# Cross-attention and FFN on one core: the FFN's inner layer built from s on 128 partitions instead of spread by TensorE, with new buffers and orders

## The chip, the cores and the metric

The kernel runs on one core of a Trainium2 chip (the profile counts five engines: PE is TensorE, DVE is VectorE, ACT is ScalarE, POOL is GpSimd, SP is the engine that issues most DMAs). The metric is the device time of one execution in microseconds (us), as the median of several runs. One further execution was profiled; its trace is what the rows below come from.

## What is computed

The input `x` is 4 batches of 2048 rows of 512 numbers, and each batch has a context of 77 rows. The layer is a cross-attention with 16 heads of 32 dimensions, followed by a small FFN, both with a layer norm ahead and a residual behind:

```python
x = x + attention(layernorm(x), ctx, ctx, mask, Wq, Wk, Wv, Wo)
# the FFN on layernorm(x):
s = x @ Win + bin_                      # 512 -> M = 64
h = relu(s[..., None] * W1 + b1)        # each of the 64 units has INNER = 16 inner ones
g = einsum('btmh,mh->btm', h, W2) + b2  # back to 64
out = g @ Wout + bout                   # 64 -> 512
```

The products of the attention and of the FFN's outer layers are made in three passes: each operand is split into two float16 parts (a high one and the rest), and high x high, high x low and low x high are added up in PSUM. The inner product `g` is a float32 multiplication.

## The kernel before, in words

The 8192 rows are 16 groups of 512 rows; a group is 4 tiles of 128 rows. The program is a software pipeline: in step i the parts AHEAD (layer norm of x, group i+2), FRONT (queries, group i+1), SOFT (logits, softmax, first two tiles of probabilities times values, group i), BACK (the other two tiles, second layer norm, `s`, group i-1) and FFN (the rest of the FFN, group i-2) run side by side. Steps -2 to 0 fill the pipeline (`fill_step`), 1 to 13 are whole (`loop_step`), 14 to 17 drain it (`drain_step`). Each engine has its own hand-written order of these parts for each of the three kinds of step, in the functions of those names; semaphores tie the engines together. There is no scheduler: what stands behind a waiting instruction on its engine waits with it.

PSUM has two banks `tr_banks`, two `mm_banks` and four `lg_banks` (two halves of logits at a time). `Ring` gives the turns of a pair of banks out in the order of `TR_ORDER` and `MM_ORDER`; a user waits until the bank's last content has been read.

What matters for the change, with the lines of the profile:

- Queries (`q`, L1626): 12 multiplications of 512 columns for each of 4 chunks; ACT copies a chunk to float16 (`q_part`, L951) and DVE the rest (`q_low`, L1301). Chunks alternate between the two `tr_banks`.
- Logits (`logits`, L1658, L1665): 8 halves in a step. Half k may start when DVE has taken half k-2 out of its banks (`maxima`, L1312 and L1316), and DVE may write half k when POOL has finished half k-4 (`p_low`, L736).
- Layer norms: DVE counts (`x_statistics`, `residual`, `h_means`), POOL makes the factors (`front_rstd`, `back_rstd`), ACT applies them (`x_normal`, L916; `h_normal`, L937) and makes the high part (`x_part`, L926; `h_part`, L947), POOL the low part (`x_low`, `h_low`), and SP turns the parts by a transposing DMA (`turn_x`, `turn_h`). `x_parts` and `h_parts` hold two tiles each, so tile t+2 waits for the transpose of tile t.
- FFN: `ffn_in` (L1713) makes `s` in 12 multiplications of 64 columns, two at a time on the two halves of the array's columns. ACT (`s_part`, L975) and DVE (`s_low`, L1367 and L1370) bring it to SBUF as two float16 parts on 128 partitions, `s_parts`. `ffn_pre` (L1721), 8 times, multiplies it with a matrix of ones, `spread`, which lays 8 units of `s` out over 128 partitions, 16 inner places each; ACT (`relus`, L985) applies W1, b1 and relu; `ffn_g` (L1730) multiplies 4 of these at a time with `w2_blocks` of 32 columns, on the four column groups of the array. `g_copy` (L990) and `g_low` (L1374) split `g` into float16 parts, `ffn_out` (L1740) makes each tile's output in 2 multiplications (both parts of `Wout` lie on the partitions of one operand), and `output` (L1382) adds it to the residual, which `store` writes out. `ffn_in` and the first four chunks run at the end of a step, the other four, `ffn_g` and the outputs in the next.

Of the kernel before, what the change touches and what calls it, by code (L numbers as in the profile page):

```python
# [39 lines left out]
P = 128  # L40
# [17 lines left out]
MJ = M // J  # L58
# [4 lines left out]
IN_SLOTS = 4  # L63
# [11 lines left out]
TR_SETUP = [("ctxT", c) for c in range(C)] + [("inner", 0), ("inner", 1)] + [(w, c) for w in ("wkT", "wqT") for c in range(C)]  # L75
TR_ORDER = {
    FILL: (
        (FRONT, "q", 0), (FRONT, "q", 1), (FRONT, "q", 2), (LATE, "wvT", 0), (LATE, "wvT", 1), (LATE, "wvT", 2),
        (LATE, "wvT", 3), (FRONT, "q", 3), (LATE, "woT", 0), (LATE, "woT", 1), (LATE, "woT", 2), (LATE, "woT", 3),
    ),  # L80
    LOOP: (
        (FFN, "pre", 4), (FFN, "pre", 5), (FFN, "pre", 6), (FFN, "pre", 7), (FRONT, "q", 0), (FRONT, "q", 1),
        (FRONT, "q", 2), (FRONT, "q", 3), (BACK, "pre", 0), (BACK, "pre", 1), (BACK, "pre", 2), (BACK, "pre", 3),
    ),
    DRAIN: (
        (FFN, "pre", 4), (FFN, "pre", 5), (FFN, "pre", 6), (FFN, "pre", 7), (FRONT, "q", 0), (FRONT, "q", 1),
        (FRONT, "q", 2), (FRONT, "q", 3), (BACK, "pre", 0), (BACK, "pre", 1), (BACK, "pre", 2), (BACK, "pre", 3),
    ),
}
# [142 lines left out]
def build(nc, x, ctx_in, mask, Wq, Wk, Wv, Wo, Win, bin_, W1, b1, W2, b2, Wout, bout, out):  # L232
    stack = ExitStack()
    with stack:
# [15 lines left out]
        win = sb("win", [P, 2, C, M], F16)  # L250
# [11 lines left out]
        units = sb("units", [P, MJ], F32)  # L262
        w2_blocks = sb("w2_blocks", [P, J, DK], F32)
        bin_col = sb("bin_col", [M, 1], F32)
        bin16 = sb("bin16", [M, 1], F32)
        b2_col = sb("b2_col", [P, 1], F32)
        wout = sb("wout", [P, D], F16)
# [7 lines left out]
        h_space = sb("h_space", [P, 2, 2 * D], F32)  # L275
        x_parts = sb("x_parts", [P, 2, 2, D], F16)
# [7 lines left out]
        s_parts = sb("s_parts", [P, ROWS], F16)  # L284
        inner = sb("inner", [P, IN_SLOTS, ROWS], F32)
# [14 lines left out]
        h_parts = h_space[:, 1, :].bitcast(F16).rearrange("p (t a d) -> p t a d", t=2, a=2)  # L300
        v_all = h_space[0:KEYS, :, :].rearrange("k a n -> k (a n)").bitcast(F16).rearrange(
# [8 lines left out]
        ctxT = inner[:, 0:C, 0:B * KEYS]  # L310
# [94 lines left out]
        def _(sp):  # L405
# [1523 lines left out]
```

## Time and profile before

| what | value |
|---|---|
| median of three runs | 879.2 us (878.3 to 879.46) |
| the profiled execution, its own time | 880.34 us |
| its span, first to last instruction | 878.5 us |
| mean granted clock of TensorE | 0.931 |
| PE / DVE / ACT / POOL busy | 752.8 / 625.4 / 515.9 / 619.6 us |

The span is cut into 40 slices on the profile's page; PE is busy in nine tenths or more of most slices between the fill and the drain, where a step takes some 47 us. A line of the timeline shows instructions of one kind in a row: their start, how long they took from the first start to the last end, their engine and line, the operand tiles and their shapes, how many they are, and, in brackets, the idle time of the engine before them and what ended it. Matmuls overlap, so the distance between two starts tells more of what PE was taken up with than the length does. In a line of the windows the times of each engine are busy times in that stretch, and PEclk is the granted clock of TensorE, 1.00 for 2.4 GHz and 0.50 for 1.2 GHz.

### The profile page before, as it was taken

What the parts mean: (1) busy time and instruction counts of PE and PEld (TensorE: products, weight loads), DVE (VectorE), ACT (ScalarE), POOL (GpSimd) and SP (SyncE); (2) the same over time, 40 slices, a digit from 0 to 9 for tenths busy, and PEclk for the clock granted to TensorE, in tenths of its full rate; (3) what the DMA queues carried; (4) which work ended last, traced back from release to release, by engine and by line L of the source; (5) the groups of instructions that cost most, each with busy time, mean ns of one, the idle gap of its engine ahead of it and who ended that gap; (6) DMA issues with size and microseconds to landing.
All of it is one profiled execution on the core that took longest, in us unless ns stands there. A gap on an engine that the chain in (4) does not pass through costs nothing.

```text
span 878.5 us, 17231 instructions
## 1 busy us (share of the span) xinstructions
PE 752.8 (86%) x6482; PEld 352.6 (40%) x6482; DVE 625.4 (71%) x1134; ACT 515.9 (59%) x833; POOL 619.6 (71%) x627
## 2 busy tenths in 40 slices
PE   6777759898989898999989898989898998979455
PEld 4433425353534444443435353534344443424121
DVE  2236468787878787887878787878888787787322
ACT  2425434848384766757474948385765758473513
POOL 6115396969697886979796969697796979595720
PEclk9889969899999999999989999989999998999877
DMA  8523454594849595777668584959486866565511
GB/s 331 149 53 80 87 119 86 113 203 108 205 81 210 109 190 111 179 147 169 132 134 193 114 187 103 218 91 202 99 184 143 183 119 120 85 132 85 132 49 72
DMA packets 329676, 120.95 MB, mean 138 GB/s; under 512 B 317295, under 2 KB 317959, under 8 KB 329595
## 3 DMA queue, kind: packets, MB, share of 16 engines
q1 hardware_dynamic: 329019, 119.22, 62.9%
q8 instruction: 51, 0.84, 0.4%
q10 hardware_dynamic: 576, 0.64, 0.2%
q14 instruction: 30, 0.25, 0.1%
HBM read 22.77 MB, written 16.78 MB: 45 GB/s over the span
## 4 chain that ended last, share of the span: by engine, by line
PE 48%; DVE 13%; ACT 12%; POOL 11%; issue 8%; DMA 6%; SPq 1%; POOLq 0%; ACTq 0%; DVEq 0%
PE mm_banks L1626 11%; PE tr_banks L1626 11%; PE mm_banks L1730 5%; PE mm_banks L1684 5%; PE lg_banks L1665 4%; ACT inner L985 3%; PE mm_banks L1740 3%; DMA xT<-x_parts 3%; PE lg_banks L1658 3%; POOL xr L713 2%; POOL h_space L703 2%; ACT x_normed L916 2%; PE tr_banks L1721 2%; DVE stats L1348 2%; DVE xr L1345 2%
## 5 line engine op out<-in xcount | busy, mean ns | idle before, releaser
L1626 PE MATMUL tr_banks<-xT,wqT 128*128 128x512 f16 x768 | 182.7, 390 | 11.9 <-DMA xT<-x_parts 9.3
L736 POOL TENSOR_TENSOR p_parts<-probs,p_parts 128x616 f16<-128x616 f32 x128 | 171.9, 1357 | 26.0 <-ACT p_parts L965 25.8
L1626 PE MATMUL mm_banks<-woT,aT 128*128 128x512 f16 x768 | 171.1, 379 | 6.7 <-issue 4.5
L730 POOL TENSOR_TENSOR probs<-probs,row_inv 128x616 f32<-128x616 f32 x128 | 154.6, 1217 | 5.0
L957 ACT ACTIVATE probs<-probs 128x616 f32<-128x616 f32 x128 | 91.1, 712 | 64.2 <-DVE probs L1316 63.7
L1316 DVE TENSOR_TENSOR probs<-lg_banks,row_max 128x616 f32<-128x616 f32 x128 | 102.4, 800 | 34.7 <-POOL p_parts L736 24.5
L1312 DVE TENSOR_REDUCE row_max<-lg_banks 128x8 f32<-128x616 f32 x128 | 99.8, 779 | 29.0 <-PE lg_banks L1665 29.0
L1626 PEld LDWEIGHTS tr_banks<-xT,wqT 128*128 128x128 f16 x768 | 74.0, 100 | 114.5 <-issue 35.2
L937 ACT ACTIVATE h_space<-xr,shift,rstd 128x512 f32<-128x512 f32 x64 | 48.9, 805 | 115.8 <-POOL shift L693 115.8
L1326 DVE TENSOR_REDUCE row_sum<-probs 128x8 f32<-128x616 f32 x128 | 98.1, 786 | 21.1 <-ACT probs L957 19.6
L1626 PEld LDWEIGHTS mm_banks<-woT,aT 128*128 128x128 f16 x768 | 72.9, 98 | 99.8 <-issue 14.6
L698 POOL TENSOR_TENSOR x_parts<-x_normed,x_parts 128x512 f16<-128x512 f32 x64 | 74.0, 1158 | 47.1 <-ACT x_parts L926 47.1
L965 ACT ACTIVATE p_parts<-probs 128x616 f16<-128x616 f32 x128 | 89.6, 714 | 29.4 <-POOL probs L730 29.1
L1721 PE MATMUL tr_banks<-s_parts,spread 128*128 128x512 f16 x128 | 54.4, 464 | 54.7 <-DVE s_parts L1370 44.0
L985 ACT ACTIVATE inner<-tr_banks,inner_cols,w_div 128x512 f32<-128x512 f32 x128 | 92.6, 775 | 8.5 <-PE tr_banks L1721 8.5
L713 POOL TENSOR_TENSOR xr<-xr,bout_rows 128x512 f32<-128x512 f32 x64 | 80.1, 1271 | 13.0 <-ACT h_space L937 13.0
L689 POOL TENSOR_TENSOR rstd<-var_eps,neg_half 128x2 f32<-128x2 f32 x32 | 22.5, 703 | 94.5 <-DVE var_eps L1359 94.4
L1684 PE MATMUL mm_banks<-pT,v_now 128*32 128x256 f16 x2304 | 73.3, 283 | 10.2 <-DMA pT<-p_parts 10.2
L1665 PE MATMUL lg_banks<-k_blocks,qT 64*128 64x154 f16 x1536 | 81.4, 243 | 0.0
L703 POOL TENSOR_TENSOR h_space<-h_space 128x512 f16<-128x512 f32 x64 | 73.2, 1161 | 6.4 <-ACT h_space L947 6.3
L1730 PE MATMUL mm_banks<-inner,w_blocks 128*32 128x512 f32 x256 | 71.3, 678 | 2.1 <-ACT inner L985 2.0
L916 ACT ACTIVATE x_normed<-xr,shift,rstd 128x512 f32<-128x512 f32 x64 | 51.1, 805 | 35.9 <-POOL shift L683 34.0
(92 smaller groups left out, 977.8 us busy)
## 6 DMA issues: line engine op xcount, KB each, us to landing
xr<-in_x SPq DMA_DIRECT2D x32, 512.0 KB, 5.1
out_x<-xr SPq DMA_DIRECT2D x32, 512.0 KB, 3.1
v_now<-v_blocks SPq DMA_DIRECT2D x6, 384.0 KB, 5.4
pT<-p_parts SPq DMA_TRANSPOSE x128, 3.7
k_blocks<-kT_all SPq DMA_DIRECT2D x64, 19.2 KB, 3.0
pT<-in_L_xattn_Wk SPq DMA_DIRECT2D x1, 1024.0 KB, 9.0
wq_raw<-in_L_xattn_Wq SPq DMA_DIRECT2D x1, 1024.0 KB, 12.9
qT<-in_L_xattn_Wv SPq DMA_DIRECT2D x1, 1024.0 KB, 15.0
```

What stands on the lines that cost most here:

```text
L713: pool.tensor_tensor(h, h, bout_rows[:, :], ALU.add).then_inc(bout_added, 1)
L730: pool.tensor_tensor(block_of(k), block_of(k), inv, ALU.mult).then_inc(probs_ready, 1)
L736: pool.tensor_tensor(p_parts[:, k % PS, 1, 0:2 * LW], probs[:, k % 4, :], p_parts[:, k % PS, 0, 0:2 * LW], ALU.subtract).then_inc(p_lowere ...
L957: act.activation(probs[:, k % 4, :], probs[:, k % 4, :], ACT.Exp, scale=DK ** -0.5 / W_SCALE)\
L985: tr.read(act.activation(inner[:, j % IN_SLOTS, :], tr.bank(step, "pre", j), ACT.Relu, bias=inner_cols[:, 1, j:j + 1], scale=w1_div[:, j:j ...
L1312: dve.tensor_reduce(top, logits, AX.X, ALU.max).then_inc(max_done, 1)
L1316: dve.tensor_tensor(probs_of(k), logits, top.unsqueeze(3).broadcast_to([P, 2, HC, KEYS]), ALU.subtract)\
L1326: dve.tensor_reduce(row_sum[:, u, :], probs[:, k % 4, :].rearrange("p (h k) -> p h k", k=KEYS), AX.X, ALU.add).then_inc(sum_done, 1)
L1626: last = pe.matmul(bank, stationary(a, c), moving(b, c), start=(n == 0), stop=(n == len(passes) - 1))
L1665: last = pe.matmul(lg_banks[:, k % 2, b, 2 * KEYS * n:2 * KEYS * (n + 1)], qT[dims, g.parity, qp, c, rows], k_blocks[dims, buffer, kp, c, ...
L1684: last = pe.matmul(bank[rows, cols], v_now[:, buffer, CUTS.index(cut), DK * (2 * b + vp):DK * (2 * b + vp + 1)], pT[:, pair, b, pp, n, :], ...
L1730: last = pe.matmul(mm.bank(step, "g", 0)[group:group + DK, :], w2_blocks[:, j, :], inner[:, j % IN_SLOTS, :], start=(j < 4), stop=(j >= 4))
```

## The change

- `s` twice: `win` has its 64 columns twice, so `ffn_in` makes the same `s` on partitions 0 to 63 and 64 to 127, in three passes, 12 multiplications of 128 columns. `s_part`, `s_low`, `ffn_pre` and `spread` go. A relu of chunk j reads `s` from PSUM and takes the column j of W1 for the lower partitions and J+j for the upper ones as its scale.
- `w2_blocks` are diagonals of 64 columns: `ffn_g` multiplies all 8 chunks at once, after the last relu, even ones on the lower half of the array's columns and odd ones on the upper; `g` then lies in two halves, which `ffn_out` adds by having `Wout` twice on the partitions, and so needs three passes (3 multiplications a tile).
- One of the two `tr_banks` is for queries alone (`q_bank`), the other for `s` and then `g` of a group (`ffn_bank`); each query chunk waits until the last one was read.
- `x_parts` and `h_parts` hold four tiles. `inner` has eight chunks (four of them in the room of `wq_raw`).
- The weights of the FFN are loaded straight to their places; W1, b1 and W2 are no longer turned on PE, and the 16 DMAs that laid out `Wout` go.
- All five engines have new orders.

```diff
-        spread = sb("spread", [P, J, P], F16)
-        w2_blocks = sb("w2_blocks", [P, J, DK], F32)
+        w2_blocks = sb("w2_blocks", [P, J, M], F32)
...
-        x_parts = sb("x_parts", [P, 2, 2, D], F16)
+        x_parts = sb("x_parts", [P, T, 2, D], F16)
...
+        q_bank, ffn_bank = tr_banks[:, 0, :], tr_banks[:, 1, :]
...
             def x_part(step, t):
                 g = step.group(2)
-                if t >= 2:
-                    act.wait_ge(x_turned[t - 2], 16 * (g.n + 1))
-                elif not step.first(-2):
-                    act.wait_ge(x_turned[t + 2], 16 * g.n)
+                if not step.first(-2):
+                    act.wait_ge(x_turned[t], 16 * g.n)
...
+            def relus(step, j):
+                g = step.group(-1 if j < EARLY else -2)
+                if j == 0:
+                    act.wait_ge(s_ready, g.n + 1)
+                act.activation(inner[j], ffn_bank, ACT.Relu, bias=inner_bias[:, j:j + 1], scale=w1_div[:, j:j + 1])\
+                    .then_inc(relu_done, 1)
...
-                tr.wait_free(pe, step, "q", o)
-                three_passes(tr.bank(step, "q", o), lambda a, c: wqT[:, a, c, P * o:P * (o + 1)],
-                             lambda b, c: xT[:, :, b, c, :], C).then_inc(tr_ready, 1)
+                if not (step.first(-1) and o == 0):
+                    pe.wait_ge(q_read, C * step.group(1).n + o)
+                three_passes(q_bank, lambda a, c: wqT[:, a, c, P * o:P * (o + 1)],
+                             lambda b, c: xT[:, :, b, c, :], C).then_inc(q_ready, 1)
...
+                else:
+                    pe.wait_ge(g_read, step.group(-1).n)
+                three_passes(ffn_bank, lambda a, c: win[:, a, c, :, :].rearrange("p a m -> p (a m)"),
+                             lambda b, c: hT[:, :, b, c, :], C).then_inc(s_ready, 1)
+
+            def ffn_g(step):
+                pe.wait_ge(relu_done, J * step.group(-2).n + J)
+                for j in range(J):
+                    last = pe.matmul(ffn_bank[M * (j % 2):M * (j % 2 + 1), :], w2_blocks[:, j, :], inner[j], start=(j < 2),
+                                     stop=(j >= J - 2))
+                last.then_inc(g_ready, 1)
...
-                for part in range(2):
-                    last = pe.matmul(mm.bank(step, "out", t), gT[:, part, P * t:P * (t + 1)], wout[:, :],
-                                     start=(part == 0), stop=(part == 1))
-                last.then_inc(mm_ready, 1)
+                three_passes(mm.bank(step, "out", t), lambda a, c: gT[:, a, P * t:P * (t + 1)],
+                             lambda b, c: wout[:, b, :], 1).then_inc(mm_ready, 1)
```

On SP the fill loses the 16 DMAs of `place_wout`, and in every kind of step the four `turn_x` now stand together ahead of `turn_h` of tiles 0 and 1 (before, `turn_h` of tile 0 stood ahead of `turn_x` of tile 3). On POOL `front_rstd` now stands between `h_low` of tiles 2 and 3, and the four `x_low` stand together ahead of `back_rstd` of tiles 0 and 1. In the fill, the last query chunk of step 0 moves behind `wo` (the output projection).

PE at the end of a whole step. Before: the last 24 multiplications of the attention's output, `s`, two pairs of spreading multiplications with a half of logits behind each (the second half belongs to the next step), and the first four chunks of `g`:

```order
L1626 MATMUL mm_banks<-woT,aT 128x512 x24
L1713 MATMUL mm_banks<-hT,win 64x512 x12
L1721 MATMUL tr_banks<-s_parts,spread 128x512 x2
L1658 MATMUL lg_banks<-mask_bias,ident 128x308 x2
L1665 MATMUL lg_banks<-k_blocks,qT 128x154 x12
L1721 MATMUL tr_banks<-s_parts,spread 128x512 x2
L1658 MATMUL lg_banks<-mask_bias,ident 128x308 x2
L1665 MATMUL lg_banks<-k_blocks,qT 128x154 x12
L1730 MATMUL mm_banks<-inner,w_blocks 32x512 x4
```

And now, from the same 24 on: `s` (in `tr_banks`), the next step's first two halves of logits and first query chunk, and then all eight chunks of `g`:

```order
L1505 MATMUL mm_banks<-woT,aT 128x512 x24
L1505 MATMUL tr_banks<-hT,win 128x512 x12
L1537 MATMUL lg_banks<-mask_bias,ident 128x308 x2
L1544 MATMUL lg_banks<-k_blocks,qT 128x154 x12
L1537 MATMUL lg_banks<-mask_bias,ident 128x308 x2
L1544 MATMUL lg_banks<-k_blocks,qT 128x154 x12
L1505 MATMUL tr_banks<-xT,wqT 128x512 x12
L1592 MATMUL tr_banks<-inner_low,w_blocks 64x512 x4
L1592 MATMUL tr_banks<-wq_raw,w_blocks 64x512 x4
```

The spreading multiplications are gone, `g` has moved from two places to one behind the first query chunk, and nothing of the FFN is left for PE between `s` and `g`.

ACT at the same place. Before, from the copy of `s` on (`x_normed` and `x_parts` are the first layer norm, `h_space` the second, `inner` the relus, `probs` an exponential, `p_parts` the copies of probabilities):

```order
L975 ACTIVATE s_parts<-mm_banks,bin 64x512
L916 ACTIVATE x_normed<-xr,shift,rstd 128x512
L926 ACTIVATE x_parts<-x_normed 128x512
L937 ACTIVATE h_space<-xr,shift,rstd 128x512 x2
L985 ACTIVATE inner<-tr_banks,inner_cols,w_div 128x512 x2
L926 ACTIVATE x_parts<-x_normed 128x512
L947 ACTIVATE h_space<-h_space 128x512
L985 ACTIVATE inner<-tr_banks,inner_cols,w_div 128x512 x2
L947 ACTIVATE h_space<-h_space 128x512
L957 ACTIVATE probs<-probs 128x616
L965 ACTIVATE p_parts<-probs 128x616
```

And now, from the first relu, which waits for `s`, to the copy of `g` (`inner_low` and `wq_raw` hold the relus' results):

```order
L903 ACTIVATE inner_low<-tr_banks,inner_bias,w_div 128x512 x2
L865 ACTIVATE h_space<-xr,shift,rstd 128x512 x2
L873 ACTIVATE h_space<-h_space 128x512
L903 ACTIVATE inner_low<-tr_banks,inner_bias,w_div 128x512
L873 ACTIVATE h_space<-h_space 128x512
L903 ACTIVATE inner_low<-tr_banks,inner_bias,w_div 128x512
L903 ACTIVATE wq_raw<-tr_banks,inner_bias,w_div 128x512
L891 ACTIVATE p_parts<-probs 128x616 x2
L903 ACTIVATE wq_raw<-tr_banks,inner_bias,w_div 128x512 x3
L883 ACTIVATE probs<-probs 128x616 x2
L891 ACTIVATE p_parts<-probs 128x616
L908 ACTIVATE gT<-tr_banks,b_col 128x512
```

All eight relus now stand behind `s`, with the second layer norm of two tiles (2 + 1 + 1 rows of `h_space`) and two copies of probabilities among them, and the copy of `g` stands behind two exponentials.

DVE where the second pair of tiles gets its residual (`xr` from `mm_banks`) and its statistics. Before, from the statistics of x on:

```order
L1283 BN_STATS stats<-xr 128x6 x2
L1345 SCALAR_TENSOR_TENSOR xr<-mm_banks,xr 128x512
L1348 BN_STATS stats<-xr 128x6
L1345 SCALAR_TENSOR_TENSOR xr<-mm_banks,xr 128x512
L1348 BN_STATS stats<-xr 128x6
L1301 TENSOR_TENSOR qT<-tr_banks,qT 128x512
L1357 BN_AGGR mean_var<-stats 128x2 x2
L1359 TENSOR_SCALAR var_eps<-mean_var 128x2
L1360 TENSOR_SCALAR minus_mean<-mean_var 128x2
```

And now, from the first residual on:

```order
L1242 SCALAR_TENSOR_TENSOR xr<-mm_banks,xr 128x512
L1245 BN_STATS stats<-xr 128x6
L1198 TENSOR_TENSOR qT<-tr_banks,qT 128x512
L1242 SCALAR_TENSOR_TENSOR xr<-mm_banks,xr 128x512
L1245 BN_STATS stats<-xr 128x6
L1180 BN_STATS stats<-xr 128x6 x2
L1254 BN_AGGR mean_var<-stats 128x2 x2
L1256 TENSOR_SCALAR var_eps<-mean_var 128x2
L1257 TENSOR_SCALAR minus_mean<-mean_var 128x2
```

The two statistics of x (from `xr`, twice, one row) have moved from ahead of the residuals to between them and the means of the second layer norm.

## Rows read from the trace of the kernel before

**Rows 1.** Busy time and share of the span by engine, from the page.

```profile
PE 752.8 (86%) x6482; PEld 352.6 (40%) x6482; DVE 625.4 (71%) x1134; ACT 515.9 (59%) x833; POOL 619.6 (71%) x627
```

**Rows 2.** Windows: us, PE, PEld, DVE, ACT, POOL busy, PEclk, DMA; one step, then twelve.

```profile
357.82:404.58 46.76, 42.83 (x399) 19.84 (x400) 38.23 (x70) 30.87 (x51) 37.91 (x38) 1.00 0.75 159
...
sum 566.19, PE 522.20 PEld 242.37 DVE 458.68 ACT 371.31 POOL 454.33; mean PE 43.52 PEld 20.20 DVE 38.22 ACT 30.94 POOL 37.86
```

**Rows 3.** Timeline of PE: start us, us, line, operation, idle before it in brackets.

```profile
360.35 2.76 PE L1626 MATMUL tr_banks<-xT,wqT 128*128 128x512 f16 x12
362.95 1.03 PE L1740 MATMUL mm_banks<-wout,gT 128*128 128x512 f16 x4
363.81 0.44 PE L1658 MATMUL lg_banks<-mask_bias,ident 128*128 128x308 bf16 x2
...
364.69 0.60 PE L1740 MATMUL mm_banks<-wout,gT 128*128 128x512 f16 x2
...
369.14 2.15 PE L1684 MATMUL mm_banks<-pT,v_now 128*32 128x256 f16 x72
...
392.00 1.49 PE L1713 MATMUL mm_banks<-hT,win 128*64 128x512 f16 x12
396.32 0.39 PE L1721 MATMUL tr_banks<-s_parts,spread 128*128 128x512 f16 x1 [2.84 <-DVE s_parts L1370]
...
407.11 2.76 PE L1626 MATMUL tr_banks<-xT,wqT 128*128 128x512 f16 x12
```

**Rows 4.** Timeline of ACT in the same step.

```profile
395.86 1.51 ACT L937 ACTIVATE h_space<-xr,shift,rstd 128x512 f32<-128x512 f32 x2
397.26 1.44 ACT L985 ACTIVATE inner<-tr_banks,inner_cols,w_div 128x512 f32<-128x512 f32 x2
398.59 0.63 ACT L926 ACTIVATE x_parts<-x_normed 128x512 f16<-128x512 f32 x1
399.11 0.63 ACT L947 ACTIVATE h_space<-h_space 128x512 f16<-128x512 f32 x1
399.63 1.45 ACT L985 ACTIVATE inner<-tr_banks,inner_cols,w_div 128x512 f32<-128x512 f32 x2
...
402.08 0.72 ACT L965 ACTIVATE p_parts<-probs 128x616 f16<-128x616 f32 x1
402.69 1.45 ACT L985 ACTIVATE inner<-tr_banks,inner_cols,w_div 128x512 f32<-128x512 f32 x2
```

**Rows 5.** Timeline of PE: f32 multiplications, in the drain and in the setup.

```profile
740.99 1.16 PE L1730 MATMUL mm_banks<-inner,w_blocks 128*32 128x512 f32 x8
...
37.29 13.93 PE L1618 MATMUL mm_banks<-aT,inner 128*77 128x512 f32 x32 [0.89 <-ACT aT L889]
```

**Rows 6.** Timeline of DVE in the step, and two groups of instructions by line.

```profile
364.87 0.79 DVE L1312 TENSOR_REDUCE row_max<-lg_banks 128x8 f32<-128x616 f32 x1
...
366.48 1.28 DVE L1382 SCALAR_TENSOR_TENSOR xr<-mm_banks,xr 128x512 f32<-128x512 f32 x2
...
L990 ACT ACTIVATE gT<-mm_banks,b_col 128x512 f16<-128x512 f32 x16 | 11.0, 686 | 2.3 <-PE mm_banks L1730 2.3
L1374 DVE SCALAR_TENSOR_TENSOR gT<-mm_banks,b_col,gT 128x512 f16<-128x512 f32 x16 | 11.9, 745 | 20.5 <-ACT gT L990 20.2
```

**Rows 7.** Windows around a fall of the clock; then PE's timeline of the drain.

```profile
346.70:350.30 3.60, 0.54 (x4) 0.12 (x3) 3.35 (x9) 3.60 (x7) 2.87 (x4) 1.00 0.63 143
350.70:354.00 3.30, 3.30 (x30) 1.80 (x28) 1.90 (x3) 3.30 (x6) 3.30 (x4) 0.50 0.35 79
...
833.82 4.03 PE L1684 MATMUL mm_banks<-pT,v_now 128*32 128x256 f16 x72 [3.97 <-DMA pT<-p_parts]
```

**Rows 8.** Timeline of PE: the last group's s, and queries of two early steps.

```profile
854.97 2.77 PE L1713 MATMUL mm_banks<-hT,win 128*64 128x512 f16 x12 [8.86 <-DMA hT<-h_space]
...
81.61 4.12 PE L1626 MATMUL tr_banks<-xT,wqT 128*128 128x512 f16 x12 [3.63 <-DMA xT<-x_parts]
...
123.21 5.28 PE L1626 MATMUL tr_banks<-xT,wqT 128*128 128x512 f16 x12 [5.02 <-DMA xT<-x_parts]
```

More of the change, by code:

```diff
@@ L71 @@
 LOOPED = 4 * (GROUPS // 4 - 1)
[L75 to L89, printed above, removed]
+TR_SETUP = [(w, c) for w in ("ctxT", "wkT", "wqT", "wvT", "woT") for c in range(C)]
 MM_SETUP = [("k", c) for c in range(C)]
@@ L759, in fill_step @@
                     divide(step, 5)
+                if ahead:
+                    x_low(step, 3)
+                if soft:
                     back_rstd(step, 0)
@@ L864, in _ @@
                         SETUP, "ctxT", c)
-            for n in range(2):
-                tr.wait_ready(act, SETUP, "inner", n)
-                cols = inner_cols[:, 2 * n:2 + n, :].rearrange("p w j -> p (w j)")
-                tr.read(act.activation(cols, tr.bank(SETUP, "inner", n)[:, 0:(2 - n) * J], ACT.Copy),
-                        SETUP, "inner", n)
             def wk_copies(step):
@@ L887, in wv_copy @@
             def wv_copy(step, c):
-                tr.wait_ready(act, step, "wvT", c)
-                tr.read(act.activation(wvT[:, c, :], tr.bank(step, "wvT", c), ACT.Copy), step, "wvT", c)
+                tr.wait_ready(act, SETUP, "wvT", c)
+                tr.read(act.activation(wvT[:, c, :], tr.bank(SETUP, "wvT", c), ACT.Copy), SETUP, "wvT", c)
             def v_copy(step, b):
@@ L1009, in fill_step @@
                     exps(step, 2)
+                if late:
+                    key_parts(step)
+                    wq_parts(step)
+                if soft:
+                    p_part(step, 1)
                     exps(step, 3)
@@ L1140, in loop_step @@
                     relus(step, 1)
-                if ahead:
-                    x_part(step, 3)
                 if soft:
+                    h_normal(step, 0)
+                    h_normal(step, 1)
                     h_part(step, 0)
@@ L1195, in drain_step @@
                     h_normal(step, 2)
-                    h_part(step, 2)
-                    h_normal(step, 3)
                 if front:
@@ L1200, in drain_step @@
                 if back:
+                    h_part(step, 2)
+                    h_normal(step, 3)
                     h_part(step, 3)
@@ L1487, in loop_step @@
                 if soft:
-                    a_low(step, 0, 1)
+                    a_low(step, 0, 0)
                 if ahead:
@@ L1645, in logits @@
                 if k < 2:
-                    for c in (2 * k, 2 * k + 1):
-                        tr.wait_read(pe, step.before(), "q", c)
+                    pe.wait_ge(q_read, C * g.n + 2 * k + 2)
                 buffer = step.v % 4 // 2
@@ L1756, in fill_step @@
                     logits(step, 1)
+                if late:
+                    late_values(step)
+                if soft:
                     logits(step, 2)
@@ L1760, in fill_step @@
                     q(step, 0)
+                if late:
+                    late_wo(step)
                 if soft:
@@ L1883, in drain_step @@
                     pv(step, 0, 1)
+                    logits(step, 6)
                 if front:
@@ L1890, in drain_step @@
                     ffn_out(step, 1)
-                if front:
-                    q(step, 3)
+                if soft:
+                    logits(step, 7)
                 if ffn:
```

825 lines of the change are left out of this document (330 added, 495 removed).

## The prediction, made before the changed kernel was run

> **What bounds the kernel now.** I read the page first: PE is busy 86% of the span and the other three at most 71% [rows 1]. Then windows over single steps: twelve steps from 168 to 735 us take 566.19 us, 47.18 each, of which PE is busy 43.52 and DVE and POOL some 38; a step in which the granted clock stayed at 1.00 takes 46.76 [rows 2]. So a step is PE's row of work plus PE's waits, and the change must be counted there. PE's timeline of a step shows one wait that matters: after `s` PE stands 2.84 us until ACT and DVE have brought `s` to SBUF [rows 3]. After it, the spreading multiplications and the two halves of `g` go at the pace of ACT's relus.
>
> **The FFN's share of a step, before.** From the start of `s` (392.00) to the first query chunk behind `g` (407.11) pass 15.11 us [rows 3]. Three halves of logits lie in it, each 0.88 (363.81 to 364.69), so 12.47 belong to the FFN: `s`, the wait, spreading, `g` and the gaps. The outputs are 8 multiplications at 0.215 (four in 0.86, 362.95 to 363.81): 1.72. Together 14.19.
>
> **The same after the change, one item at a time.**
> - `s`: 12 multiplications of 128 columns, like a query chunk, which takes 2.60 (360.35 to 362.95) [rows 3].
> - Outputs: 12 instead of 8, at 0.215: 2.58.
> - Wait for the relus. `ffn_g` now waits for the eighth relu, and on ACT there stand, from `s` on, 8 relus, 4 activations of the second layer norm and 2 copies of probabilities. From start to start two relus take 1.33 (397.26 to 398.59), two of `h_normal` 1.40, one of `h_part` 0.52, a copy 0.61 [rows 4]. The sum is 8 x 0.665 + 1.40 + 2 x 0.52 + 2 x 0.61 = 8.98, and with the last one's own end (+0.13) and 0.2 for the semaphore 9.3 us from the end of `s`. PE has only two halves of logits and one query chunk in between, 2 x 0.88 + 2.60 = 4.36. PE stands 4.94 us. This takes the place of the 2.84 that go, and of the gaps among the spreading multiplications.
> - `g`: 8 float32 multiplications, in pairs on the two halves of the columns. No row shows float32 on 64 columns. A float32 multiplication runs as two passes; 32 such passes in sequence took 13.93, so 0.87 a multiplication, and four on four column groups together took at most 1.16 (8 passes) [rows 5]. Bounds: 2 x 1.16 = 2.3 if it cost no more than now without the waits, 8 x 0.87 = 7.0 if nothing paired. The nearest row is `s` itself, 64 columns on two halves: 12 in 1.49, as six would take alone [rows 3]. So pairs: 4 x 0.87 = 3.5.
> - The sum: 2.60 + 9.3 + 3.5 - 4.36 + 2.58 = 13.62 against 14.19. PE's own step falls by 0.57, from 46.76 to 46.2.
>
> The Trainium skill speaks against the price of `g` ("TensorE: Matmul & The Clock Gate", Part 3, measured speedup): three column tiles gave 2.38 times, not 3. By that share a pair would give 1.6 times, `g` 4.4 us instead of 3.5, and the forecast would be 14 us higher; here the row of `s` shows the full factor of two, so I stay with it.
>
> **What follows behind `g`.** `ffn_g` used to be split, its first half early in the step; now everything of the FFN hangs on one late end. From the end of `g`, ACT copies (0.69), DVE makes the low part (0.75) and takes half 2 of the logits out (1.61, 364.87 to 366.48) [rows 6], 3.05 and two or three semaphores; meanwhile PE has two halves of logits and two outputs, 1.76 + 1.29 = 3.05. Half 4 of the logits waits for DVE: 0.3. Then two outputs on DVE (1.2) and half 3 (1.61) stand against 0.88 + 1.29 on PE: half 5 waits 0.6. Bounds: 0, if DVE runs ahead, to 2, if the second pair's `a_low`, which stand behind the means of x, also hold up `wo`. I take 0.9: step 47.1.
>
> **The clock.** In the trace the granted clock falls from 1.00 to 0.50 (1.2 GHz) once in most steps, just after PE's wait: from 346.70 to 350.30 PE was busy 0.54 of 3.60, and from 350.70 to 354.00 the clock was 0.50 [rows 7]. Work at that clock takes twice as long (72 multiplications 4.03 against 2.15) [rows 3, 7]. Before, that stretch holds little but spreading multiplications at ACT's pace, and its cost is in the mean: 47.18 - 46.76 = 0.42. Now a wait of some five us stands right ahead of 3.5 us of dense float32. Bounds: 0 if the clock holds, 3.5 if all of `g` runs at 0.50; a stretch of 3.3 at half speed loses 1.7 of work, and I take 1.2, since part of it falls into the wait. Step 48.3, 1.1 above the 47.18 of before. Thirteen whole steps: **+15 us**.
>
> **What lies beside other work, and the rest.**
> - ACT loses `s_part`, DVE `s_low`, both in the wait that goes. Both of them and POOL stay under 40 us of a 48 us step.
> - Four buffers of `x_parts`: queries waited 3.63 and 5.02 us for transposes in two early steps [rows 8]; these may go, up to -8.6. The loop has no such wait worth a term: there `turn_x` of tile 3 lands during PE's wait for the relus, and if it is late it eats from that.
> - One bank for queries: in step -1 the four chunks stand in a row and each waits for two copies like those of `g` (0.69 + 0.75): +4.4. Together with the line above -4.
> - SP loses 16 DMAs in step 0; `h_normal` of step 0 waits for DMAs that are now later. Covered by PE's fill, nothing; without that cover some 2 us.
> - Drain: in the last three steps no query or logits fill the wait for the relus. The last `s` ran at the low clock (2.77 for 12 in pairs [rows 8]; 12 singles 5.2, +2.4); then 8 relus and `g` (5.5 + 3.5 to 7.0) take the place of some 12.7, and three-pass outputs add 0.9. Altogether +3.
>
> 880.34 (the profiled execution) + 15 - 4 + 3 = 894. Its time is 1.1 above the median of the runs, so the forecast for the median is **893 us**, own range 884 to 906.
>
> **Rivals.**
> 1. *The clock holds: faster.* The place is PE's wait ahead of `g`. The query chunk stands in its middle, and its transposes may land late, so that the wait falls in two short pieces; the work at 1.00 that follows then loses nothing. With that the step is 46.2 to 47.1, 13 x (-1.0 to -0.1) - 1 - 1.1: 865 to 877, middle 871. For it: the step at clock 1.00 exists [rows 2], with a wait of 2.84. Against: both pieces together are twice that. It decides by whether the granted clock over `g` is 1.00.
> 2. *The second layer norm is late.* `h_means` of the second pair now stands behind two statistics of x (DVE), and `front_rstd` between `h_low` 2 and 3 (POOL), so the transposed h of tile 3 comes some 2.5 us later than now, against a margin of a few us ahead of `ffn_in`. If `ffn_in` waits 1.5 a step: +20, 912. For it: the same chain held the last `s` for 8.86 [rows 8], though with no other work to cover it. It decides at a PE wait on hT in whole steps.
> 3. *Pairs of 64 columns do not overlap in float32*: +3.5 in each of 16 groups, 949. Against: [rows 5] show that float32 does overlap on column groups.
>
> That the change does not do what it says I leave out: the orders show it on each engine.
>
> **Chances.** Forecast 0.55, rival 1 0.25, rival 2 0.13, rival 3 0.07. The range 866 to 914 leaves out rival 3, the low end of 1 and part of 2, some 0.2. A difference of 0.2% (1.8 us) is about what runs of this kernel can tell. Of rival 1 the part without an early DVE (877) is near no change, 0.08; faster 0.18, slower 0.74.
>
> **What would show it.** PE idle ahead of L1592 of about 5 us a step with ACT's relu (L903) as its releaser; `g` as 16 passes in 3.5 us at clock 1.00 and more at 0.50; a step of 48.3; small waits of PE on DVE's `probs` behind `g`. I am wrong if a step is under 47.2, if PE's idle time ahead of `g` is under 3.5 us, if `g` at full clock takes 7, or if PE's greatest wait is one on hT or xT.

## The result, and the profile after

The changed kernel takes **882.55 us** (median of 11 runs, 879.7 to 887.9) against 879.04 for the kernel before, run beside it: ratio 1.0056, 95% interval 1.0035 to 1.0078. A control of the same kernel beside the experiments gave 883.61 and 1.0052 (1.0034 to 1.0069). So it is slower, as forecast, by a third of the forecast's 1.6%. The execution that was profiled first is the longest of its runs, 887.94; the control's profiled execution took 883.16. I read both.

The page of the changed kernel, first execution (against [rows 1]):

```profile
PE 744.9 (84%) x6416; PEld 354.3 (40%) x6416; DVE 608.7 (69%) x1097; ACT 519.4 (59%) x816; POOL 615.2 (69%) x621
```

PE lost 8 us of work and the kernel became slower: the waits grew. PE's groups by line, same execution (busy, mean, idle time ahead, who ended it):

```profile
L1505 PE MATMUL tr_banks<-xT,wqT 128*128 128x512 f16 x768 | 199.4, 415 | 51.3 <-DMA xT<-x_parts 45.3 <-DVE qT L1198 4.5 <-DVE woT L1152 1.5
L1505 PE MATMUL tr_banks<-hT,win 128*128 128x512 f16 x192 | 46.6, 394 | 10.3 <-DMA hT<-h_space 10.3
L1592 PE MATMUL tr_banks<-inner_low,w_blocks 128*64 128x512 f32 x128 | 39.7, 751 | 27.3 <-ACT wq_raw L903 27.3
```

The greatest wait is on the transposes of x ahead of queries, the second on the eighth relu ahead of `g`. A step of it, PE's timeline:

```profile
541.12 2.75 PE L1505 MATMUL tr_banks<-hT,win 128*128 128x512 f16 x12
...
548.05 4.44 PE L1505 MATMUL tr_banks<-xT,wqT 128*128 128x512 f16 x12 [2.52 <-DMA xT<-x_parts]
553.55 1.94 PE L1592 MATMUL tr_banks<-inner_low,w_blocks 128*64 128x512 f32 x8 [1.06 <-ACT wq_raw L903]
555.32 1.89 PE L1592 MATMUL tr_banks<-wq_raw,w_blocks 128*64 128x512 f32 x8
557.14 0.45 PE L1537 MATMUL lg_banks<-mask_bias,ident 128*128 128x308 bf16 x2
...
563.20 0.44 PE L1537 MATMUL lg_banks<-mask_bias,ident 128*128 128x308 bf16 x2 [0.45 <-DVE probs L1213]
...
583.63 5.34 PE L1505 MATMUL mm_banks<-woT,aT 128*128 128x512 f16 x24 [0.38 <-issue]
588.81 2.75 PE L1505 MATMUL tr_banks<-hT,win 128*128 128x512 f16 x12
```

`s` starts at 541.12 and `g` at 553.55, 12.4 us later; that distance is 12.44 in nine of the twelve whole steps. `q(0)` waits 2.52 for xT and takes 4.44 instead of 2.75: the low level of the clock lies on it, as windows over PE's wait, that stretch and `g` show (PEclk is the third number from the end; 0.50 is 1.2 GHz):

```profile
544.90:548.00 3.10, 0.63 (x13) 0.39 (x12) 2.12 (x4) 2.72 (x5) 3.02 (x4) 1.00 0.75 139
548.95:552.35 3.40, 3.40 (x9) 0.96 (x7) 0.00 (x0) 3.40 (x7) 3.40 (x4) 0.50 0.23 44
553.55:557.14 3.59, 3.58 (x16) 1.06 (x17) 3.37 (x6) 2.04 (x3) 3.51 (x5) 1.00 1.04 198
```

`g` takes 3.59 (553.55 to 557.14). ACT in the same stretch:

```profile
543.91 1.45 ACT L903 ACTIVATE inner_low<-tr_banks,inner_bias,w_div 128x512 f32<-128x512 f32 x2
545.73 1.52 ACT L865 ACTIVATE h_space<-xr,shift,rstd 128x512 f32<-128x512 f32 x2 [0.38 <-POOL shift L638]
547.16 0.61 ACT L873 ACTIVATE h_space<-h_space 128x512 f16<-128x512 f32 x1
...
550.19 1.31 ACT L891 ACTIVATE p_parts<-probs 128x616 f16<-128x616 f32 x2
551.40 2.10 ACT L903 ACTIVATE wq_raw<-tr_banks,inner_bias,w_div 128x512 f32<-128x512 f32 x3
```

ACT is never idle from the first relu to the last but for 0.38. Windows of the control: the two long steps, a common one, and the sum of the twelve:

```profile
341.91:391.91 50.00, 44.48 (x394) 20.71 (x393) 37.53 (x67) 31.36 (x50) 37.85 (x39) 0.93 0.73 141
391.91:441.17 49.26, 43.13 (x393) 20.41 (x393) 37.32 (x67) 31.35 (x50) 37.84 (x39) 0.97 0.66 148
...
584.44:632.16 47.72, 43.26 (x393) 20.44 (x393) 37.33 (x67) 31.34 (x50) 37.85 (x39) 0.96 0.73 152
...
sum 577.00, PE 519.58 PEld 245.76 DVE 447.44 ACT 376.41 POOL 454.58; mean PE 43.30 PEld 20.48 DVE 37.29 ACT 31.37 POOL 37.88
```

Ten of its twelve steps last 47.7 to 48.1, with a low stretch in each; in the two long ones the low clock or a late `q(0)` reaches `g`. In the first execution three steps are longer than 48.5. Of the 4.8 us between the two profiled executions 2.1 lie in the twelve steps and 2.0 in the fill; the other runs have no trace.

**Where the time went.** The span, cut at the starts of `s` (they can be read off PE's timeline; before, the first is at 155.85, the thirteenth at 722.36, the last at 854.97):

| part | forecast | first execution | control |
|---|---|---|---|
| fill, to the first `s` | -4 | -2.9 | -4.9 |
| twelve whole steps | 12 x 1.1 = +13.2 | 579.1 - 566.5 = +12.6 | 577.0 - 566.5 = +10.5 |
| the three steps of the drain | +1.1 (as a thirteenth whole step) | -4.3 | -4.9 |
| from the last `s` to the end | +3 | +2.2 | +2.1 |
| sum | +13 (+14 in the forecast, which took +15 for the thirteen steps) | +7.6 | +2.8 |

### The profile page after: what moved, and what is told of

It is laid out like the page before. It is cut to its first block, busy times and chain, and to the rows that moved or that the text cites. A ratio compares the mean times of both kernels' runs of the same rounds, so it can differ in the third digit from the quotient of the medians.

```text
span 886.2 us, 16835 instructions
## 1 busy us (share of the span) xinstructions
PE 744.9 (84%) x6416; PEld 354.3 (40%) x6416; DVE 608.7 (69%) x1097; ACT 519.4 (59%) x816; POOL 615.2 (69%) x621
## 4 chain that ended last, share of the span: by engine, by line
PE 52%; DVE 14%; ACT 13%; POOL 9%; issue 6%; DMA 5%; SPq 1%; POOLq 0%; DVEq 0%; ACTq 0%
PE mm_banks L1505 16%; PE tr_banks L1505 14%; PE tr_banks L1592 7%; PE mm_banks L1563 7%; ACT wq_raw L903 3%; ACT inner_low L903 2%; DVE row_max L1209 2%; ACT p_parts L891 2%; DMA pT<-p_parts 2%; DVE xr L1270 2%; PE lg_banks L1544 2%; PE mm_banks L1497 2%; POOL p_parts L681 2%; DMA xT<-x_parts 2%; DVE probs L1213 2%
## 5 line engine op out<-in xcount | busy, mean ns | idle before, releaser
L1505 PE MATMUL tr_banks<-xT,wqT 128*128 128x512 f16 x768 | 199.4, 415 | 51.3 <-DMA xT<-x_parts 45.3
L883 ACT ACTIVATE probs<-probs 128x616 f32<-128x616 f32 x128 | 90.6, 708 | 47.8 <-DVE probs L1213 47.8
L877 ACT ACTIVATE qT<-tr_banks 128x512 f16<-128x512 f32 x64 | 37.8, 590 | 124.1 <-PE tr_banks L1505 124.1
L1544 PE MATMUL lg_banks<-k_blocks,qT 64*128 64x154 f16 x1536 | 74.6, 229 | 0.0
L1537 PE MATMUL lg_banks<-mask_bias,ident 128*128 128x308 bf16 x256 | 56.6, 302 | 18.5 <-DVE probs L1213 13.1
L1563 PE MATMUL mm_banks<-pT,v_now 128*32 128x256 f16 x2304 | 68.8, 273 | 3.2 <-DMA pT<-p_parts 3.2
L1242 DVE SCALAR_TENSOR_TENSOR xr<-mm_banks,xr 128x512 f32<-128x512 f32 x64 | 44.0, 687 | 37.8 <-PE mm_banks L1505 37.8
## 6 DMA issues: line engine op xcount, KB each, us to landing
wq_raw<-in_L_xattn_Wq SPq DMA_DIRECT2D x1, 1024.0 KB, 12.6
```

Of the source, the lines that this page charges most:

```text
L883: act.activation(probs[:, k % 4, :], probs[:, k % 4, :], ACT.Exp, scale=DK ** -0.5 / W_SCALE)\
L1505: last = pe.matmul(bank, stationary(a, c), moving(b, c), start=(n == 0), stop=(n == len(passes) - 1))
L1544: last = pe.matmul(lg_banks[:, k % 2, b, 2 * KEYS * n:2 * KEYS * (n + 1)], qT[dims, g.parity, qp, c, rows], k_blocks[dims, buffer, kp, c, ...
L1563: last = pe.matmul(bank[rows, cols], v_now[:, buffer, CUTS.index(cut), DK * (2 * b + vp):DK * (2 * b + vp + 1)], pT[:, pair, b, pp, n, :], ...
```

## The experiments

Theory **T**: a whole step is set by ACT's row from `s` to the eighth relu; the low stretch of the clock falls on `q(0)` and the waits around it, which that row hides, and so costs little. Rival **X**: the wait for the transposes of x, with `q(0)` in front of `g`, sets it. Rival **C**: the clock over `g` sets the loss, as the prediction's clock term had it.

### 1. The layer norm out of the relus' row

```diff
 # ACT, end of a step; the same move on POOL (h_low, add_bout) and SP (turn_h)
-    h_normal(step, 0); h_normal(step, 1); h_part(step, 0); ... h_part(step, 1)
 # ACT, next step, behind p_part(step, 3)
+    h_normal(step.before(), 0); h_normal(step.before(), 1)
+    h_part(step.before(), 0); h_part(step.before(), 1)
```

> The changed kernel with one move: the second layer norm of tiles 0 and 1 (two normalisations, two copies, their low parts, their transposes) is taken out from between the relus and put 30 us later into the next step, where ACT and POOL are idle. Theory T (the length of ACT's row from s to the eighth relu sets when g starts, always 12.44 us after the start of s): ACT's row gets shorter by 1.40 + 2 x 0.52 = 2.4, g starts at +10.0, and 12 steps are shorter by about 2.4: 882.6 - 29 = 853, if the parts of the probabilities and the transposes of x keep up; where q(0), which waits for the transposes of x, ends at +9.6 it is just out of the way. Rival X (the transposes of x and q(0) in front of g are the wait): g stays near +12 and the time stays at 880 to 885. Rival C (the clock takes it back, the low stretch falling on g instead of q(0)): g starts at +10 but takes 5.2 instead of 3.6 in most steps, the gain is some 0.8 a step, 873.

Measured: 884.19, ratio 1.0071 (1.0045 to 1.0097). No gain. PE's timeline of two steps:

```profile
451.28 2.75 PE L1521 MATMUL tr_banks<-xT,wqT 128*128 128x512 f16 x12 [2.56 <-DMA xT<-x_parts]
453.96 1.94 PE L1608 MATMUL tr_banks<-inner_low,w_blocks 128*64 128x512 f32 x8
...
484.94 5.34 PE L1521 MATMUL mm_banks<-woT,aT 128*128 128x512 f16 x24 [1.28 <-issue]
...
544.55 4.44 PE L1521 MATMUL tr_banks<-xT,wqT 128*128 128x512 f16 x12 [2.49 <-DMA xT<-x_parts]
548.91 1.94 PE L1608 MATMUL tr_banks<-inner_low,w_blocks 128*64 128x512 f32 x8
```

`g` no longer waits for a relu, but for `q(0)`, and `q(0)` is at the low clock in all steps but one. In that one (`s` at 444.30) `g` starts at +9.66 and the step takes 45.8. In the others it starts at +11.3 to +13.1. The time is rival X's number (880 to 885), and with ACT's row shortened `q(0)` is what `g` waits for, as X has it. What makes `q(0)` late is mostly the clock: in the step at 444.30 it waits 2.56 for xT, takes 2.75 and is in time; in the three steps behind that one it waits 2.49 to 2.62, takes 4.38 to 4.44 and is not. That ACT's row sets the step of the changed kernel, and the clock on `q(0)` the step of this one, is what experiments 2 to 7 put to the test: T was half the answer, and C had the right cause in the wrong place.

The move has a price, too. Of the 2.8 us by which `g` comes earlier in the step at 444.30, the step keeps 1.9 (45.8 against 47.7), since PE then stands 1.28 ahead of `wo` and not 0.38. That wait is 1.0 to 1.3 in most steps with the moved layer norm (in experiments 6 and 7 as well) and some 0.4 without it; what causes it was not tried.

### 2. `g` ahead of `q(0)`

```diff
+    ffn_g(step)
     q(step, 0)
-    ffn_g(step)
```

> The changed kernel with one swap on PE in the whole steps: g stands ahead of q(0). T: the eighth relu comes when it came, g starts at +12.44 still, PE waits 2.6 more for it, and q(0) then adds its 2.6 behind; of that some 1 us is taken from the small waits behind g (0.45 on DVE's probabilities, 0.5 to 0.9 on their transposes). +1.6 to +2.6 in 13 steps: 903 to 916. X: with q(0) and its wait of 2.5 us gone from the front, g starts earlier than +12 and the time does not rise: 875 to 885. C has no say but for the clock: a wait of 7 us in one piece, and g at the low clock in most steps, would add 1.7 a step to T's number, 925 to 938.

Measured: 925.87, ratio 1.0549 (1.0522 to 1.0576). X falls as the cause in the changed kernel: with `q(0)` out of the way `g` still starts at +12.42. The time lies in the range in which the clock on `g` is added to T's number (925 to 938). PE's timeline:

```profile
528.03 3.27 PE L1592 MATMUL tr_banks<-inner_low,w_blocks 128*64 128x512 f32 x8 [7.99 <-ACT wq_raw L903]
531.14 1.88 PE L1592 MATMUL tr_banks<-wq_raw,w_blocks 128*64 128x512 f32 x8
532.96 2.76 PE L1505 MATMUL tr_banks<-xT,wqT 128*128 128x512 f16 x12
```

After 8 us without work `g` takes 4.93 (528.03 to 532.96) instead of 3.59, and the granted clock in its first part is 0.59 on the mean of a window:

```profile
528.00:531.40 3.40, 3.37 (x10) 1.11 (x12) 3.18 (x6) 2.04 (x3) 3.32 (x5) 0.59 1.57 208
```

`q(0)` in front had been a shield for it.

### 3. All relus right behind `s`

```diff
 # ACT, end of a step
-    relus 0, 1; h_normal 0, 1; h_part 0; relu 2; h_part 1; relu 3
+    relus 0 to 7; h_normal 0, 1; h_part 0, 1
 # ACT, next step: relus 4 to 7 go, g_copy ahead of exps(step, 1); DVE: g_low ahead of sums(step, 0)
```

> The changed kernel with ACT's order changed: all eight relus stand right behind s, and the layer norm and the two copies of probabilities behind them; the copy of g moves ahead of the second exponential and DVE's low part of g ahead of the sums. T: the eighth relu ends 5.5 us after s, so g waits for q(0) alone and starts at about +9.8; but the copies of probabilities come 2 us later, POOL's low parts and the first half's maxima behind them, so the halves of logits behind g wait about 1.5 to 2 for DVE: a gain of 0.8 to 1.5 a step, 863 to 872. X: g stays near +12, and the later copies make it slower: 885 to 910. C: g starts at +9.8 and takes 5.2: no gain, 880 to 890.

Measured: 917.54, ratio 1.0454 (1.0427 to 1.0482): no theory's number. `g` starts at +9.6 to +12.8, yet most steps take 50.3 to 50.6 (50.8 on the mean). Timeline of POOL in one step (`s` at 661.02):

```profile
670.04 2.49 POOL L658 TENSOR_TENSOR xr<-xr,bout_rows 128x512 f32<-128x512 f32 x2 [3.28 <-ACT h_space L865]
672.49 2.28 POOL L648 TENSOR_TENSOR h_space<-h_space 128x512 f16<-128x512 f32 x2
674.71 2.67 POOL L681 TENSOR_TENSOR p_parts<-probs,p_parts 128x616 f16<-128x616 f32 x2
```

And of DVE, a little later:

```profile
676.11 0.80 DVE L1203 TENSOR_TENSOR probs<-lg_banks,row_max 128x616 f32<-128x616 f32 x1 [9.16 <-POOL p_parts L681]
```

I had priced ACT's copies of probabilities (2 us later) and not what stands ahead of their low parts in POOL's queue: the additions and low parts for the layer norm. So the layer norm, 3.5 us later on ACT, kept POOL idle for 3.28 and brought DVE's first half of logits to +15.1 instead of +11.8. Over the whole run PE's waits for DVE's `probs` grew from 13.1 us (first execution of the changed kernel) to 47.4, which is as much as this order lost. In experiment 1 the layer norm leaves POOL's row too; another order on POOL was not tried.

### 4. The waits of PE filled

```diff
+    filler(step, 9)     # wqT x woT into the bank of out 0
     q(step, 0)
+    filler(step, 10)
     ffn_g(step)
```

> The changed kernel with idle multiplications put into PE's waits of every whole step: 9 (2.0 us) ahead of q(0) and 10 (2.2 us) between q(0) and g, into a bank that the outputs overwrite. They compute nothing that is used. T: they fit into the two waits of 2.5 and 2.8 us, so nothing moves but the clock; the low stretch after the wait goes, and since it falls on q(0) or the wait in most steps, only 0.1 to 0.5 a step comes back: 876 to 882, with the runs closer together than 879.7 to 887.9. C (the prediction's clock term of 1.2 a step): 882.6 - 13 x 1.2 = 867. If the clock still falls with the waits filled, it is not the wait that lets it fall: 882 to 890.

Measured: 883.81, ratio 1.0073 (1.005 to 1.0097). Window over the twelve whole steps:

```profile
152.56:727.95 575.39, 549.25 (x4933) 262.33 (x4933) 446.30 (x804) 375.50 (x589) 454.43 (x457) 1.00 0.74 149
```

PE's timeline in one of them (`s` at 632.46):

```profile
639.39 2.75 PE L1505 MATMUL tr_banks<-xT,wqT 128*128 128x512 f16 x12 [0.47 <-DMA xT<-x_parts]
641.98 2.32 PE L1592 MATMUL mm_banks<-woT,wqT 128*128 128x512 f16 x10
644.87 1.94 PE L1597 MATMUL tr_banks<-inner_low,w_blocks 128*64 128x512 f32 x8 [0.57 <-ACT wq_raw L903]
```

The granted clock is 1.00 over all twelve steps, `q(0)` takes 2.75, and `g` starts at +12.41 here, as in the common step without the idle multiplications: 47.95 a step on the mean, against 48.08 in the control and 48.26 in the first execution. A clock held at its upper level brings 0.1 to 0.3 us a step in this kernel, not 1.2, and C (867) falls here.

That is net of what the idle multiplications cost: where xT lands late, the ten stand between `q(0)` and `g`, which then starts at up to +13.0; five of the twelve steps take 48.1 to 48.6, and the time is 1.8 above T's range. The most that the low stretches can cost is the distance of the two means from 47.7, which a step takes with the low stretch on `q(0)` (control) and without one (47.67 here): 0.4 in the control, 0.6 in the first execution.

### 5. The control

> The changed kernel once more, unedited, beside the others on one chip, and for the profile of a second execution. Its first profiled execution was the longest of its runs (887.9). T: in this one the low stretch of the clock falls on q(0) or on the wait in nearly all whole steps, g starts at +12.44 in them and a step is 47.7, not 48.3: a time of 880 to 884. If steps are 48.3 again, the prediction's clock term stands and the profiled execution was no exception.

Measured: 883.61, in T's range, with the windows shown above: 48.08 a step, between the expectation's two values, and 47.8 without the two long ones. The low stretch reaches `g` in two steps here and in three of the first execution.

### 6 and 7. Both moves together

Experiment 1 with 9 idle multiplications ahead of `q(0)` and 2 behind it; then with the 9 alone.

> The changed kernel with the layer norm of tiles 0 and 1 in the next step, as before, and idle multiplications in PE's waits: 9 ahead of q(0), 2 behind it. With the layer norm moved alone, q(0) ran at the low clock in nearly every step (4.06 us instead of 2.75) and became the last thing ahead of g; in the one step where it ran at full clock g started at +9.66 and the step took 45.81. T, completed by this (g starts at the later of the eighth relu and q(0), and q(0) is late by the clock alone): q(0) takes 2.75 in all steps, g starts at +9.7, steps of 45.8 to 46.2 and 882.5 - 12 x 1.7 = 862 (858 to 868). Rival: something later in the step (aT of the second half, the transposes of x) holds each step at 47.5 whatever g does: 878 to 884, with g at +9.7 all the same.

Measured: 869.67, ratio 0.9887 (0.9867 to 0.9908): T's mechanism, 1.7 us above its range: `q(0)` takes 2.75 in all twelve steps, but `g` starts at +10.0 to +11.3, later where xT lands late.

> The layer norm of tiles 0 and 1 in the next step and 9 idle multiplications ahead of q(0), as in the run before, but none between q(0) and g: with the layer norm moved nothing is left there to fill, and the two multiplications that stood there (0.43 us) were on the path. T: g starts 0.4 earlier, at +9.6 where the transposes of x are in time; 12 x 0.4 = 5 us less, 865 (862 to 867), and q(0) stays at full clock. If the clock falls again for want of the two, q(0) or g takes some 1.5 longer in most steps: 875 to 884.

Measured: **863.93**, ratio 0.9835 (0.9818 to 0.9853), faster than both kernels. Window over its twelve steps:

```profile
152.12:709.03 556.91, 522.97 (x4814) 250.23 (x4813) 458.46 (x804) 373.52 (x589) 455.94 (x457) 1.00 0.77 154
```

PE's timeline in one (`s` at 570.58):

```profile
574.94 2.12 PE L1608 MATMUL mm_banks<-woT,wqT 128*128 128x512 f16 x9
577.59 2.75 PE L1521 MATMUL tr_banks<-xT,wqT 128*128 128x512 f16 x12 [0.54 <-DMA xT<-x_parts]
580.27 1.94 PE L1613 MATMUL tr_banks<-inner_low,w_blocks 128*64 128x512 f32 x8
```

Moving the layer norm alone gives nothing (884.2), filling PE's wait alone gives nothing (883.8), and both give 19 us. `g` starts at the later of two ends, the eighth relu's and that of `q(0)` at the low clock, which lay some 1 us apart; each move takes one of them away. The two multiplications between `q(0)` and `g` had cost 5.7 us, 0.5 a step.

### 8. The transposes of x hastened

```diff
 # DVE: x_means(step) ahead of a_low(step, 0, 0)
 # POOL: add_bout(step, 2), (step, 3) from behind back_rstd(step, 1) to the end of the step
```

> The same with the transposes of x hastened: on DVE the means of x ahead of the low part of aT, on POOL the two additions of the output bias to tiles 2 and 3 moved from ahead of the second layer norm's low parts to the end of the step. T: g now starts when q(0) ends, and q(0) starts when the transposes of x land (+6.9 to +8.1), so the means' 0.7 (0.35 of it, if POOL's low part of h stays in front) come off each step: 12 x 0.35 to 0.8, 855 to 861. Rival: PE's wait of 1.3 us for aT ahead of wo, which this does not touch, holds the step: 864 to 867.

Measured: 864.09, ratio 0.9829 (0.9807 to 0.985), the same as experiment 7. Steps in which nothing was late became 0.3 shorter (45.5 instead of 45.8); the twelve together gained 1.7 us, and the first step of the drain took 48.4 instead of 46.5, with a wait of 4.40 for DVE's `probs` in it (0.68 in experiment 7). The time is the rival's, its reason is not: PE's wait ahead of `wo` is 0.42 in most steps instead of some 1.3. Neither theory's step is shown by it: nothing to keep.

### 9. Two buffers again

The tiles of `x_parts` and `h_parts` are indexed by `t % 2`, with the waits of the kernel before.

> The changed kernel with two buffers for the parts of x and h again, and the waits of the kernel before; the orders stay. The prediction's price for this part is all in the fill (up to 8.6 us of waits for the transposes of x, and -4 together with the one query bank). T: in the fill the first s starts 3 to 8 us later than 153.0; in the whole steps the copies of tiles 2 and 3 of x wait for the transposes of tiles 0 and 1, xT comes 2 to 4 us later, q(0) ends at +12 to +14 and is then what g waits for: 0 to 1.5 a step. 886 to 910. Rival (the buffers are worth nothing, and the gain of the fill is of the orders): first s at 153, 882 to 884.

Measured: 937.71, ratio 1.0665 (1.0634 to 1.0696), beyond what I expected. The first `s` starts at 177.92 instead of 153.0, and half of the twelve steps take about 49.85 (50.3 on the mean). ACT's timeline, in the fill and in a whole step:

```profile
130.56 0.63 ACT L856 ACTIVATE x_parts<-x_normed 128x512 f16<-128x512 f32 x1 [8.09 <-DMA xT<-x_parts]
...
534.16 0.63 ACT L856 ACTIVATE x_parts<-x_normed 128x512 f16<-128x512 f32 x1 [2.38 <-DMA xT<-x_parts]
```

`q(0)` is late, as I had it, and in five of the twelve steps it is what `g` waits for. What I had not seen is that ACT is late as well: it stands 2.38 us on tile 2 of x, the relus behind it come later, and in the other seven steps the eighth relu releases `g`, in most of them at +14.58. The new orders, which do the four tiles of x in one row, live on the four buffers; without them they lose 54 us against the control.

### 10. `g` ahead of `q(0)`, with the wait filled

```diff
+    filler(step, 30)
+    ffn_g(step)
     q(step, 0)
-    ffn_g(step)
```

> The swap of g and q(0) once more, with 30 idle multiplications (6.5 us) in the wait of 7 us that then stands right ahead of g. With the swap alone g took from +12.42 to +16.8 in most steps (3.06 at full clock), and a step 51.2 instead of 47.7. T: of these 3.5 us, 2.4 to 2.7 are q(0) behind g and the rest is the low clock on g; with the wait filled g ends at +15.5, a step takes 49.8 to 50.0, and the time is 925.9 - 13 x 1.3 = 909 (905 to 912). That is the clock term of the prediction measured in the place where nothing stands between the wait and g. If the time stays at 922 or more, the low clock on g has nothing to do with the wait ahead of it.

Measured: 907.33, ratio 1.0322 (1.0296 to 1.0348). PE's timeline:

```profile
557.04 6.65 PE L1592 MATMUL mm_banks<-woT,wqT 128*128 128x512 f16 x30
565.15 1.94 PE L1597 MATMUL tr_banks<-inner_low,w_blocks 128*64 128x512 f32 x8 [1.46 <-ACT wq_raw L903]
566.92 1.89 PE L1597 MATMUL tr_banks<-wq_raw,w_blocks 128*64 128x512 f32 x8
568.74 2.76 PE L1505 MATMUL tr_banks<-xT,wqT 128*128 128x512 f16 x12
```

`g` takes 3.59 again and a common step 49.91 instead of 51.2. (The expectation's +16.8 and 3.06 are not on this scale: from the start of `g` to that of `q(0)` experiment 2 has 4.93.) The price of the clock where nothing stands between the wait and `g` is 1.3 us a step. The prediction's 1.2 was about the right size for an order that the kernel does not have.

## Why the prediction was right and wrong

- **`s`, outputs, `g`: right, but for 0.4.** `g` was put at 3.5 and takes 3.59, against 8 x 0.87 in sequence [rows 5], a factor of 1.94; `s` takes 2.59 (2.60 forecast) and the outputs 2 x 1.47 = 2.94 (2.58). The estimate from the share that the Trainium skill gives ("TensorE: Matmul & The Clock Gate", Part 3, measured speedup), 1.6 times and 4.4 us, is not what these rows show. Rival 3 is out.
- **The wait for the relus: right in kind, 0.5 short.** The eighth relu releases `g` in ten of the twelve whole steps of the first execution and in eleven of the control's, but at +12.44 and not at 2.60 + 9.3 = 11.9; 0.38 of it is ACT's wait for POOL ahead of `h_normal`. Two of the prediction's own signs of being wrong came: PE's greatest wait is one on xT, and directly ahead of `g` PE stands 1.06 and not 3.5 or more. The wait is there, but cut up by a late `q(0)`: in the step shown 2.52 for xT, 1.69 by which `q(0)` is longer at the low clock, and 1.06 for the relu make 5.3, forecast 4.94. Behind `g` the 0.9 is right in size and half in kind: 0.45 is a wait for DVE, the other 0.38, ahead of `wo`, has no releaser in the profile. The step without the clock is thus 47.7, not 47.1.
- **The clock: wrong, the first step that failed.** "A stretch of 3.3 at half speed loses 1.7 of work, and I take 1.2, since part of it falls into the wait." The low stretch comes in every step, as forecast, but in most it falls on `q(0)`, which the relus' row hides. It costs 0.4 to 0.6 a step at most, and holding the clock brought 0.1 to 0.3 (experiment 4); experiments 2 and 10 give 1.3 for the order in which it would have hit. I had written in rival 1 that `q(0)` stands in the middle of the wait, and did not ask what time that leaves: `q(0)` at the low clock ends at +11.4 in the step shown, before the relus. Nor did I compare the single steps of the kernel before: this one has a low stretch (0.96) and takes 46.75, as much as the step at 1.00 (46.76 [rows 2]), so the 0.42 between that step and the mean is not what a low stretch costs as such.

```profile
452.26:499.01 46.75, 43.27 (x399) 20.07 (x400) 37.76 (x70) 30.76 (x51) 37.46 (x39) 0.96 0.70 158
```

The relus' +0.6 and the clock's -0.6 to -0.8 nearly cancel, so that the step of 48.3 came out at 48.08 and 48.26 is luck.
- **The drain: wrong, the second and larger one.** "Thirteen whole steps" counted the first step of the drain, which has an order of its own; there, and in the two steps behind, I priced nothing but a longer step. They are 4.3 to 4.9 us shorter than before, which against +1.1 is over half of the miss of 10 us. The largest piece, 2.6 in the last step but one, can be read from PE's timelines, of the kernel before and then of the control:

```profile
813.63 1.49 PE L1713 MATMUL mm_banks<-hT,win 128*64 128x512 f16 x12 [0.94 <-DVE xr L1382]
...
816.88 2.75 PE L1505 MATMUL tr_banks<-hT,win 128*128 128x512 f16 x12 [0.46 <-DMA hT<-h_space]
835.96 2.15 PE L1563 MATMUL mm_banks<-pT,v_now 128*32 128x256 f16 x72
```

Before, the 72 multiplications of probabilities with values started 20.2 us after `s` (813.63 to 833.82), waited for their transposes and ran at the low clock, 4.03 [rows 7]; now they start 19.1 after it, right behind `g`, and take 2.15. The mean granted clock of this step is the same, 0.80 and 0.81, but its low part now falls on `g` (5.32 instead of 3.59) and not on these. What in the drain's gain is the order and what the clock was not tried, so the cause of this part stays open. The tail, +3 forecast, is +2.1 and +2.2.
- **The fill: right in its sum, by luck.** -4 forecast, -2.9 and -4.9 measured. The row of four chunks is as forecast: three waits of 1.42 for the copies. The waits for the transposes of x, 3.63 and 5.02 before, did not go: they are 3.27 and 3.10, so that 2.3 of the 8.6 came off. What did go is a wait of 3.96 for the turned probabilities, of which the prediction says nothing. The first execution's two lines, and the one from before:

```profile
84.06 4.44 PE L1505 MATMUL tr_banks<-xT,wqT 128*128 128x512 f16 x12 [3.27 <-DMA xT<-x_parts]
118.60 4.55 PE L1505 MATMUL tr_banks<-xT,wqT 128*128 128x512 f16 x12 [3.10 <-DMA xT<-x_parts]
...
100.91 3.53 PE L1684 MATMUL mm_banks<-pT,v_now 128*32 128x256 f16 x72 [3.96 <-DMA pT<-p_parts]
```

With the new orders the four buffers are worth 25 us in the fill (experiment 9); the orders and the buffers come as one.
- **Rival 1** had its place right (in most steps `g` runs at 1.00) and its gain wrong, for the step that is left when the clock holds is 47.7. **Rival 2** is out: no whole step waits for hT.

## What to carry to other kernels

Price a low stretch of the clock on the instructions that it falls on, and ask whether these are on the path at all: work that stands between a wait and the costly stretch is a shield. The trace of before may already have steps with and without a low stretch to compare. Where a start waits for the later of two ends that lie close together, neither removal shows anything by itself; try both at once before a theory is dropped. And when a step is moved on one engine, follow its products into the queues of the others: POOL's order made one way of freeing the relus cost 34 us and the other gain 19, once the clock was held.

## What was not expected of the hardware

That idle multiplications in two waits of 2.5 and 2.8 us a step keep the granted clock at 1.00 over 575 us, where without them it fell to 0.50 once in nearly every step, and that this is worth nothing by itself.
